# Attention, feed-forward and quantizer of an eight-core decoder kernel, regrouped

## What was changed

- Attention: of a head's four diagonal key tiles, tiles 1 and 3 share a step, and tile 2 shares a step with that of the next head. There are 544 steps, all with full 128x1024 exps.
- Quantizer: the squares go from ScalarE to GpSimd (`pool_qs`), and VectorE's four parts of a tile change their order. `QPACE` is stretched over 544 steps.
- Output projection: the residual has eight slots in place of four, two of them loaded during attention and four at its end.
- Feed-forward: two groups of 1024 tokens; a column block of gate and up weights is loaded once for both halves of 512 tokens. Gate and up use four pairs of banks (psA and psB), and the down projection of 1024 tokens runs as one block behind them.

```diff
 def dve_q(k, q, m):
     n, part = m // 4, m % 4
     if part == 0 and n < NQ:
-        dve_qa(k, q, n)
-    elif part == 1 and n < NQ:
+        dve_qmax(k, q, n)
+    elif part == 1 and n:
+        dve_qt(k, q, n - 1)
+    elif part == 2 and n < NQ:
+        dve_qscale(k, q, n)
         dve_qy(k, q, n)
-    elif part == 2 and n:
-        dve_qt(k, q, n - 1)
     elif part == 3 and n:
         dve_qq(k, q, n - 1)
...
-def act_qs(k, q, n):
+def pool_qs(k, q, n):
     W = q_width(k, n)
-    k.se.wait_ge(q.y, n + 1)
+    y = k.QLD[:, n % 3, 0:W]
+    k.ge.wait_ge(q.y, n + 1)
     if n >= 3:
-        k.se.wait_ge(q.tr[n % 3], 32 * (n // 3))
-    k.se.activation(k.QS2[:, n % 3, 0:W], k.QLD[:, n % 3, 0:W], AF.Square).then_inc(q.sq, 1)
+        k.ge.wait_ge(q.tr[n % 3], 32 * (n // 3))
+    k.ge.tensor_tensor(k.QS2[:, n % 3, 0:W], y, y, op=ALU.mult).then_inc(q.sq, 1)
 def pool_qf(k, q, n):
     W = q_width(k, n)
     sq = blocks(k.QS2[:, n % 3, 0:W])
+    if n + 1 < NQ:
+        pool_qs(k, q, n + 1)
     k.ge.wait_ge(q.b, n + 1)
     k.ge.tensor_tensor(sq, sq, per_block(k.QTS[:, n % 3, 0:W // 16], W), op=ALU.mult).then_inc(q.out, 1)
...
+def unit0(c, h):
+    kinds = [("full", kt) for kt in range(4 * c)] + [("d0", 4 * c), ("d31", 4 * c + 3)]
+    return kinds + [("d2", 4 * c + 2)] if h % 2 == 0 else kinds
...
+        if st.kind == "d31":
+            t.matmul(bank[:, 0:128], keys, k.QP[r, h, q + 384:q + 512], start=True, stop=False, tile_position=(64 * j, 0))
+        elif st.kind == "d2":
+            mm = t.matmul(bank.rearrange("p (a b) -> p a b", a=2), keys, k.QP[r, h:h + 2, q + 256:q + 512],
+                          start=True, stop=False, tile_position=(64 * j, 0))
+        else:
+            mm = t.matmul(bank, keys, k.QP[r, h, q:q + 512], start=True, stop=st.kind == "full",
+                          tile_position=(64 * j, 0))
+    if st.kind == "d31":
         for j in range(2):
...
+def blocks0(st):
+    c, h, kt = st.c, st.h, st.kt
+    if st.kind == "d31":
+        return [(h, kt, 0, 3)] + [(h, kt - 2, b, b) for b in range(1, 4)]
+    if st.kind == "d2":
+        return [(h, kt, 0, 2), (h, kt, 1, 3), (h + 1, kt, 2, 2), (h + 1, kt, 3, 3)]
+    return [(h, kt, b, b) for b in range(4)]
...
-        e.activation(k.U0[:, i % 4, :, off:512], k.psA[:, b:b + 2, off:512], AF.Exp).then_inc(s.ex, 1)
-        if k.qs < NQ and pace(max(i - 4, 0)) >= 4 * k.qs + 3:
-            act_qs(k, k.q, k.qs)
-            k.qs += 1
...
-QPACE = ((0, 0), (64, 3), (192, 28), (384, 78), (640, 156))
+NS0 = UNIT_END[-1]
+QPACE = ((0, 0), (40, 3), (144, 30), (312, 86), (NS0, 160))
...
+def sp_wo_load(k, j):
+    if j == 0:
+        k.sy.wait_ge(k.s_att.ms, 12)
+    elif j == 2:
+        k.sy.wait_ge(k.s_att.sc, len(steps0()))
+    elif j == 6:
+        k.sy.wait_ge(k.s_att.ms, 16)
+    elif j >= 8:
+        k.sy.wait_ge(k.st[j // 2 % 4], 32)
+    k.sy.dma_start(out=xwo(k, j), in_=k.xr[:, j, :].rearrange("p (a b) -> p a b", a=4)).then_inc(k.ld4[j // 2 % 4], 16)
...
+def gu_pair(k, n):
+    return (k.psB if n % 4 < 2 else k.psA)[:, 2 * (n % 2):2 * (n % 2) + 2, :]
+
+
+def ffn_group(g):
+    return g // 12, g % 12 // 2, g % 2
+
+
+def pool_ffn_load(k, s, n):
+    oc, w = n % 6, OCS[n % 6]
     for i, src in enumerate(("wqgT_s", "wquT_s")):
-        k.ge.dma_start(out=k.WGU[:, g % 2, i, :, 0:w], in_=k.h[src][oc][:, :, 0:w]).then_inc(s.w[g % 2], 16)
+        k.ge.dma_start(out=k.WGU[:, n % 2, i, :, 0:w], in_=k.h[src][oc][:, :, 0:w]).then_inc(s.w[n % 2], 16)
 def pool_ffn(k, s):
     g_ = k.ge
     pool_ffn_load(k, s, 1)
     for g in range(24):
-        if g < 22:
+        if g % 2 and g < 21:
             g_.wait_ge(s.gu, 4 * g + 4)
-            pool_ffn_load(k, s, g + 2)
...
+def pe_ffn_down(k, s, jg):
+    t = k.te
+    t.wait_ge(s.wd, 16 * 6)
+    t.wait_ge(s.tr[0], TR0 + 16 * (6 * jg + 5))
+    t.wait_ge(s.h, 48 * jg + 46)
+    for d in range(4):
+        pe_down(k, s, jg, d, 0, 20)
+    t.wait_ge(s.tr[0], TR0 + 16 * (6 * jg + 6))
+    for d in range(4):
+        pe_down(k, s, jg, d, 20, 22).then_inc(s.dm, 1)
+    t.wait_ge(s.h, 48 * jg + 48)
+    for d in range(4, 16):
+        if d == 8:
+            t.wait_ge(s.tr[1], TR0 + 16 * (6 * jg + 6))
+        if d >= 8:
+            t.wait_ge(s.dn, 16 * jg + d - 3)
+        pe_down(k, s, jg, d, 0, 22).then_inc(s.dm, 1)
...
+            if n == 0:
+                t.wait_ge(k.s_att.oe, 64)
+            elif n == 2:
+                t.wait_ge(k.s_wo.add, 16)
+            elif n == 48:
+                t.wait_ge(s.dn, 4)
+            elif n == 50:
+                t.wait_ge(s.dn, 16)
+            if n >= 4:
+                t.wait_ge(s.h, n - 3)
...
-            if jg and i in DOWN:
-                d = 8 * (jg - 1) + DOWN.index(i)
-                if i == DOWN[0]:
-                    t.wait_ge(s.wd, 16 * 6)
-                    t.wait_ge(s.tr[0], TR0 + 16 * 3 * jg)
-                    t.wait_ge(s.tr[1], TR0 + 16 * 3 * jg)
-                if d >= 4:
-                    t.wait_ge(s.dn, d - 3)
-                pe_down(k, s, d, k.psB[:, d % 4, :], 0, 22).then_inc(s.dm, 1)
...
+def dve_ffn_x1(k, s, jg):
+    for part in range(4):
+        dve_ffn_q(k, s, 12 * jg + 11, part)
+    for d in range(16 * jg, 16 * jg + 8):
+        dve_down_add(k, s, d)
+    dve_x1_stat(k, s, 2 * jg)
+    dve_x1_norm(k, s, 2 * jg)
+    for d in range(16 * jg + 8, 16 * jg + 16):
+        dve_down_add(k, s, d)
```

More of the change, by code:

```diff
@@ L3 @@
 from contextlib import ExitStack
+from itertools import accumulate
 import numpy as np
@@ L353, in dve_qa, with dve_qscale @@
     dve_block_max(k, t, d)
+def dve_qscale(k, q, n):
+    v = k.ve
+    j, W = k.qt[n][0], q_width(k, n)
+    t, r = k.QTS[:, n % 3, 0:W // 16], k.QR[:, n % 2, 0:W // 16]
     v.drain()
@@ L448, in sp_q @@
         sp_qload(k, q, n)
-    for n in range(quants(640)):
+    for n in range(quants(NS0)):
         for c in range(1, 4):
@@ L452, in sp_q @@
                 sp_y0(k, s, c - 1)
+                if c == 3:
+                    sp_wo_load(k, 0)
+                    sp_wo_load(k, 1)
         sp_qload(k, q, n + 3)
@@ L663, in sp_proj @@
     sy.wait_ge(s.zr, 64)
[L669 to L676, removed]
-def steps0():
[L680 to L685, removed]
+Step = namedtuple("Step", "c h n kind kt")
@@ L688, in unit_end @@
+def unit0(c, h):
+    kinds = [("full", kt) for kt in range(4 * c)] + [("d0", 4 * c), ("d31", 4 * c + 3)]
+    return kinds + [("d2", 4 * c + 2)] if h % 2 == 0 else kinds
+def steps0():
+    return [Step(c, h, n, kind, kt) for c in range(4) for h in range(16) for n, (kind, kt) in enumerate(unit0(c, h))]
+UNIT_END = tuple(accumulate(len(unit0(c, h)) for c in range(4) for h in range(16)))
 def unit_end(c, h):
-    return 16 * 2 * c * (c + 1) + (h + 1) * (4 * c + 4)
+    return UNIT_END[16 * c + h]
@@ L692, in pe_s0 @@
 def pe_s0(k, s, i, st):
     t = k.te
-    c, h, n, kt, off = st
-    cols = slice(512 * c + off, 512 * c + 512)
-    diag = kt >= 4 * c
+    c, h, kt = st.c, st.h, st.kt
     if i >= 2:
         t.wait_ge(s.ex, i - 1)
+    q = 512 * c
     for j in range(2):
-        mm = t.matmul(k.psA[:, 2 * (i % 2) + j, off:512], k.KP[64 * j:64 * j + 64, h // 4, 128 * kt:128 * kt + 128],
-                      k.QP[64 * j:64 * j + 64, h, cols], start=True, stop=not diag, tile_position=(64 * j, 0))
-    if diag:
-        for j in range(2):
-            mm = t.matmul(k.psA[:, 2 * (i % 2) + j, off:off + 128], k.idb[:], k.NEGM[:], start=False, stop=True)
@@ new lines, in pe_s0 @@
+    if st.kind == "d31":
+        for j in range(2):
+            t.matmul(k.psA[:, 2 * (i % 2) + j, 128:512], k.KP[64 * j:64 * j + 64, h // 4, 128 * kt - 256:128 * kt - 128],
+                     k.QP[64 * j:64 * j + 64, h, q + 128:q + 512], start=False, stop=False, tile_position=(64 * j, 0))
+    if st.kind != "full":
+        two = k.NEGM.unsqueeze(1).broadcast_to((128, 2, 128))
+        for j in range(2):
+            bank = k.psA[:, 2 * (i % 2) + j, :]
+            if st.kind == "d0":
+                mm = t.matmul(bank[:, 0:128], k.idb[:], k.NEGM, start=False, stop=True)
+            elif st.kind == "d31":
+                mm = t.matmul(bank[:, 0:256].rearrange("p (a b) -> p a b", a=2), k.idb[:], two, start=False, stop=True)
+            else:
+                mm = t.matmul(bank.rearrange("p (a b) -> p a b", a=2)[:, :, 0:128], k.idb[:], two, start=False, stop=True)
@@ L708, in pe_pv0 @@
+    mm.then_inc(s.sc, 1)
+def blocks0(st):
+    c, h, kt = st.c, st.h, st.kt
+    if st.kind == "d31":
[3 more added lines that the diff above has]
+    return [(h, kt, b, b) for b in range(4)]
 def pe_pv0(k, s, i, st):
     t = k.te
-    c, h, n, kt, off = st
+    c, h = st.c, st.h
+    t.wait_ge(s.ex, i + 1)
     m = 16 * c + h
-    t.wait_ge(s.ex, i + 1)
@@ L713, in pe_pv0 @@
-    if n == 0 and m >= 2:
+    if st.n == 0 and h % 2 == 0 and m >= 2:
         t.wait_ge(s.oe, m - 1)
+    if st.kind == "d2" and m >= 1:
+        t.wait_ge(s.oe, m)
     for j in range(2):
-        for b in range(off // 128, 4):
```

(164 more changed lines are left out.)

38 lines of the change are left out of this document (15 added, 23 removed).

## The program it belongs to

```python
# layer 0, attention: 16 heads, 4 kv heads, head dim 64 split into two halves of 32, rope, causal
s1 = einsum('bhqd,bhkd->bhqk', q1, k1) * scale ; s2 likewise from q2, k2
y  = (softmax(s1) - lam * softmax(s2)) @ v        # 2048 x 2048 per head
y  = y / rms(y) * rms_weight ; x1 = x + y @ Wout.T
# layer 0, feed-forward, FP4: blocks of 16 along the last dim
def fp4_quant_dequant(x):
    scale = max(max(abs(xb)) / 6.0, 1e-12)
    return GRID[searchsorted(MID, abs(xb / scale))] * sign(xb) * scale
h = silu(fp4_linear(xn, w_gate)) * fp4_linear(xn, w_up)    # 1024 -> 2816
x1 = x1 + fp4_linear(h, w_down)                             # 2816 -> 1024
# layer 1: a linear attention (theta, phi, g), then two layers of windowed attention and a gated MLP
```

## The kernel as it stood

| what | us |
|---|---|
| measured, median of 3 (lowest, highest) | 3089.96 (3086.97, 3179.67) |
| the profiled execution: its time / its span | 3089.6 / 3088.0 |
| PE busy over the span | 2647.2 (86%) |
| VectorE (DVE) busy | 1649.0 (53%) |
| ScalarE (ACT) busy | 1444.0 (47%) |
| GpSimd (POOL) busy | 366.6 (12%) |

### Its profile

How to read it: one execution, slowest core, us unless ns; L and a number is a source line. 1 busy time by engine, 2 the same in 40 slices (tenths; PEclk the granted TensorE clock), 3 DMA queues, 4 the chain that set the end, 5 groups by cost and what they waited for, 6 DMA issues and landing times.

```text
span 3088.0 us, 47446 instructions; the slowest of 8 cores (3071.4 to 3088.0 us)
## 1 busy us (share of the span) xinstructions
PE 2647.2 (86%) x17140; PEld 1314.5 (43%) x17320; DVE 1649.0 (53%) x1934; ACT 1444.0 (47%) x1876; POOL 366.6 (12%) x258
## 2 busy tenths in 40 slices
PE   3987778777766789989899886999999886999998
PEld 2444444444432344444444442444444452444444
DVE  7856998898973666766446443221214635221223
ACT  5778899999940222221247855110105875110110
POOL 0000223223231221212100000000000000000000
PEclk9977887877888899999999898999999998999999
DMA  7320437656669666675653003422443012430434
GB/s 188 62 75 24 95 94 157 147 138 150 163 191 249 162 169 144 150 177 101 145 84 57 13 18 62 75 45 35 75 79 56 8 22 41 77 64 14 76 92 157
DMA packets 328497, 303.33 MB, mean 98 GB/s; under 512 B 261968, under 2 KB 270416, under 8 KB 323152
## 3 DMA queue, kind: packets, MB, share of 16 engines
q1 hardware_dynamic: 289952, 180.74, 24.6%
q0 software_dynamic: 38320, 119.55, 19.1%
HBM read 275.46 MB, written 42.47 MB: 103 GB/s over the span
## 4 chain that ended last, share of the span: by engine, by line
PE 63%; ACT 15%; issue 6%; DMA 5%; DVE 5%; DVEq 2%; SPq 1%; POOL 1%; ACTq 1%; POOLq 0%
PE psA L1735 19%; PE psB L1756 10%; ACT ARENA L757 7%; PE psA L700 5%; PE psB L1054 4%; PE psA L1498 3%; DMA ARENA<-wquT_s 3%; PE psB L717 3%; PE psA L1072 3%; ACT ARENA L1649 3%; PE psA L1075 3%; PE psA L1702 2%; PE psA L1511 2%; PE psA L569 2%; PE psA L704 1%
## 5 line engine op out<-in xcount | busy, mean ns | idle before, releaser
L1735 PE MATMUL psA<-QBUF,ARENA 128*128 128x512 bf16 x2696 | 597.1, 381 | 23.5 <-DVE ARENA L1884 20.3
L757 ACT ACTIVATE ARENA<-psA 128x1024 bf16<-128x1024 f32 (+3 forms) x640 | 542.3, 897 | 73.9 <-PE psA L704 34.4
L1735 PEld LDWEIGHTS psA<-QBUF,ARENA 128*128 128x128 bf16 x2752 | 270.1, 98 | 350.6 <-issue 30.4
L700 PE MATMUL psA<-ARENA 64*128 64x512 bf16 (+3 forms) x1280 | 275.6, 421 | 158.5 <-ACT ARENA L757 144.9
L1828 ACT ACTIVATE ARENA<-psA,B1GC 128x512 bf16<-128x512 f32 x168 | 115.2, 687 | 612.0 <-PE psA L1735 612.0
L1884 DVE SCALAR_TENSOR_TENSOR ARENA<-psA,B1AC,ARENA 128x512 bf16<-128x512 f32 (+1 forms) x176 | 131.9, 750 | 476.9 <-ACT ARENA L1828 468.2
L1756 PE MATMUL psB<-ARENA 128*128 128x512 bf16 x1382 | 305.0, 379 | 1.4
L717 PE MATMUL psB<-ARENA 128*128 128x65 bf16 x4352 | 286.1, 213 | 1.2 <-ACT ARENA L757 0.6
L717 PEld LDWEIGHTS psB<-ARENA 128*128 128x128 bf16 x4352 | 218.0, 110 | 115.5 <-issue 115.5
L1072 PE MATMUL psA<-ARENA 128*128 128x512 bf16 (+1 forms) x750 | 178.6, 381 | 69.6 <-DMA ARENA<-wquT_s 55.7
L418 POOL TENSOR_TENSOR ARENA<-ARENA,QBUF 128x2048 bf16<-128x2048 bf16 (+1 forms) x42 | 151.4, 3606 | 626.7 <-DVE ARENA L391 626.7
(11 more groups left out here) (288 smaller groups left out, 3617.2 us busy)
## 6 DMA issues: line engine op xcount, KB each, us to landing
ARENA<-w POOLq DMA_DIRECT2D x84, 512.0 KB, 5.1
ARENA<-wqgT_s POOLq DMA_DIRECT2D x20, 1024.0 KB, 5.9
ARENA<-wquT_s POOLq DMA_DIRECT2D x20, 1024.0 KB, 10.2
ARENA<-x_in SPq DMA_DIRECT2D x32, 512.0 KB, 7.8
x_s<-ARENA SPq DMA_DIRECT2D x32, 512.0 KB, 5.6
ARENA<-x_s SPq DMA_DIRECT2D x32, 512.0 KB, 4.6
QBUF<-wg SPq DMA_DIRECT2D x22, 512.0 KB, 4.6
QBUF<-wu SPq DMA_DIRECT2D x22, 512.0 KB, 4.1
```

What stands on the lines that cost most here:

```text
L700: mm = t.matmul(k.psA[:, 2 * (i % 2) + j, off:512], k.KP[64 * j:64 * j + 64, h // 4, 128 * kt:128 * kt + 128], k.QP[64 * j:64 * j + 64, h, ...
L757: e.activation(k.U0[:, i % 4, :, off:512], k.psA[:, b:b + 2, off:512], AF.Exp).then_inc(s.ex, 1)
L1735: mm = t.matmul(k.psA[:, 2 * (st % 2) + ag, :], k.W1S[:, n % 4, ag, ic, :], k.XH[:, ic, c:c + 512], start=(ic == 0), stop=(ic == 7))
```

## Forecast, written ahead of the run

The prediction took VectorE to become attention's limit and to bound the feed-forward's gate and up groups as much as PE. Gains of 50 (attention), 20 (projection) and 80 us (feed-forward) made 150, giving 2940 us, between 2885 and 3000.

## Timing with the edit

The kernel needs nearly the same time, 0.5% more.

The changed kernel took 3103.6 us (median of 5 runs, 3102.47 to 3105.49), the kernel before 3089.96 us beside it. The ratio is 1.005, with a 95% interval of 1.003 to 1.007: slower by half a per cent where 150 us less were forecast.

What follows compares the result with a forecast made beforehand.

Steps and rivals of the forecast that it cites:

- The step: Attention: GpSimd's scaling of 3.67 us and a square taken at the same size fit, as a tile comes every 13 us or more.
- the sum for attention: Attention: ScalarE needs some 580 us of 690; VectorE keeps its passes and becomes the limit; 50 us less.
- VectorE as the limit: Attention: VectorE, busy 89% of the late part, keeps all its passes, gets one more tile and becomes the limit.
- the 640 us: Attention: the time forecast for the stage, taken down by 50 us from 690.
- 20 us less: Output projection: early residual loads in eight slots take away about 20 of the 26 us in which PE is not busy.
- 80 us less: Feed-forward: weights loaded half as often, with twice the time to land, bring 500 us in place of 582.
- The mis-sized term: Feed-forward, gate and up: 22 full groups' worth at 15 us, 330 us, bound by VectorE as much as by PE.
- 19 for all seams: Feed-forward: 19 us for seams, added to 330 us of groups and 151 us of down projection.
- the 500 forecast: Feed-forward: 330 us of groups, 151 of down projection and 19 of seams.
- 582 us: Feed-forward: the time before the change that the forecast of 500 us was set against, for a gain of 80.
- strongest counter-case: Attention and feed-forward: slow squares add 3 us or more per tile, PE and VectorE wait by turns; about 3095 us; within 2%: 0.06.

## Afterwards

### Why the prediction was wrong

**The main cause.** The squares that moved to GpSimd hold off VectorE's passes with two operands in SBUF, and these passes hold off the squares. VectorE, close behind ScalarE in the kernel before, thereby became the limit of attention, and what the squares cost it exceeds what they freed on ScalarE. With the squares back on ScalarE, in VectorE's old order and with all else of the change in place, the kernel took 3024.5 to 3035.5 us against 3103.6 as changed (0.979 and 1.005 of the kernel before); attention fell from 721.2 to 669.2 us and the projection from 98.7 to 72.2. On the kernel before, the squares on GpSimd alone cost 2.1% (1.6 to 2.6): attention grew from 690.0 to 730.2 us, with VectorE busy 387 of 401 us in its late part, where it had been 320 of 360.

**Where the forecast failed.** The step was: GpSimd has two operations of about 3.7 us for each tile, the square and the scaling, and a tile comes every 13 us or more, so that fits. It weighed GpSimd's own time and, in the sum for attention, put what its instructions do to VectorE's at nothing. The size of the square was right: 3.60 us when nothing stands in its way, beside 3.67 for the scaling; and GpSimd, busy 227 of 393 us of late attention, did have the room. But four wide passes of VectorE make up 9.15 us of each tile: the block maximum, a multiplication, and the third and fourth pass, which combine a value and its square. Three of them have two operands in SBUF; only the block maximum, of 2.28 us, has one. Two GpSimd instructions of 3.6 us can't hide under that. In the changed kernel VectorE's third pass took up to 5.68 us for its 2.28, and averaged 3.58; the last pass of a head's evacuation averaged 1.66 us where it was 0.86 with the squares on ScalarE. These two account for most of VectorE's busy time over the span rising from 1664 us with the squares on ScalarE to 1746 as changed: 49 us for 38 third passes and 51 for 64 evacuations, less 28 us for small instructions that the new order takes out of the scaling's way. On top come 12.8 us in which VectorE stood waiting for a square.

The Trainium skill, "SBUF — State Buffer", section "Who interferes with whom", calls the port pair that DVE and GpSimd share an exclusive lock, says that a DVE instruction with two SBUF inputs contends with a GpSimd instruction that reads SBUF, and that issue order decides who blocks. The trace of the changed kernel agrees: a third pass that began 0.14 us behind a scaling took 3.38 us longer than alone. The same section says that tensor_reduce never contends on trn2; the trace of the kernel before with the squares on GpSimd agrees, as the reduce kept its 2.28 us under a scaling.

**VectorE as the limit was right; the 640 us held only without the collision, and in part by luck.** The forecast had VectorE replace ScalarE as the limit and attention fall to 640 us. VectorE is busy 93% of late attention, held-off time included. With GpSimd's squares cut to 128 columns, the rest of them left out and nothing else altered, attention took 641.7 us, VectorE was busy 299 of 313 us in its late part, and the whole kernel took 3015 to 3018. But the 640 were not added up from VectorE's passes, and in that kernel two things that the forecast did not count cancel: the scaling still holds the third pass (3.06 us for 2.28), and a small tensor_scalar that it used to hold is mostly free (0.38 us where it was 1.34). With full squares on ScalarE the limit is shared: VectorE was busy 313 of 340 us, ScalarE 318, and attention took 669.2.

**The order of VectorE's parts is not the cause.** With the old order and the squares still on GpSimd the kernel took 3114.9 to 3123.0 us. The wait moved from the third pass (3.58 to 2.28 us) to the fourth (2.38 to 3.56 us).

**The projection.** Forecast were 20 us less, from residual loads that are early; it took 10 us more, and the loads are not what decides its start. TensorE begins at 912.8 us, and VectorE makes the first add only at 937.3, 24.5 us later, which costs TensorE up to 19.0 us in one wait: VectorE still has quantizer passes and two evacuations to do. In the kernel before that delay was 15.0 us, of which 10.8 were a wait for a residual load. With squares of 128 columns the delay was still 21.3 us and the stage took 89.4, no less than the 88.7 before, so the length of the squares can account for the loss but not for the gain that is missing; VectorE was the limit of attention there too and ended it behind TensorE. With the quantizer as before, where ScalarE was as busy as VectorE, the first add came 4 us after TensorE's start and the stage took 72.2 us: 16.5 less, near the forecast. The eight slots did not end the waits for residual loads; VectorE's fell from 37.0 to 25.4 us.

**The feed-forward.** Forecast were 80 us less; there were 28.7, from 555.9 to 527.2. The mechanism held: behind weight loads the gate matmuls now wait 6.4 us in all, where it was 55.7. Their two groups in the changed kernel show what is left, waits for VectorE (L1309):

```profile
L1163 PE MATMUL psA<-ARENA 128*128 128x512 bf16 (+1 forms) x377 | 84.4, 365 | 17.5 <-DVE QBUF L1309 17.1
L1163 PE MATMUL psB<-ARENA 128*128 128x512 bf16 (+1 forms) x377 | 84.2, 364 | 25.6 <-DVE QBUF L1309 18.9 <-DMA ARENA<-wquT_s 6.4
```

The mis-sized term is the gate and up phases, forecast at 15 us a group and 330 us together. They took 182.0 and 188.2 us, 40 more. The timeline of the changed kernel, VectorE over one such group:

```profile
1107.39 0.69 DVE L1309 TENSOR_TENSOR QBUF<-QBUF,psB 128x512 f32<-128x512 f32 x1 [0.79 <-ACT QBUF L1219]
1108.17 2.29 DVE L314 TENSOR_REDUCE qib<-QBUF 128x128 f32<-128x2048 f32 x1
...
1112.42 2.29 DVE L1244 TENSOR_TENSOR QBUF<-QBUF 128x2048 f32<-128x2048 f32 x1
1114.63 0.68 DVE L1309 TENSOR_TENSOR QBUF<-QBUF,psA 128x512 f32<-128x512 f32 x1
1116.87 2.29 DVE L1247 SCALAR_TENSOR_TENSOR QBUF<-QBUF 128x2048 f32<-128x2048 bf16 x1 [1.56 <-ACT QBUF L1178]
...
1122.94 0.69 DVE L1309 TENSOR_TENSOR QBUF<-QBUF,psB 128x512 f32<-128x512 f32 x1 [0.79 <-ACT QBUF L1219]
```

From one group's first multiply to the next is 15.55 us, and 2.35 of that are two waits of VectorE for ScalarE: 1.56 for the square of what VectorE has just written, 0.79 for a silu that waits for VectorE's fourth pass. The 0.55 us above the forecast's 15 make 12 us over its 22 groups; the other 28 lie at the start of each phase, in single groups that took up to 18.8 us, and in a half-wide group of each phase that took 14.8 us where the forecast counts half a group. With the feed-forward squares cut to 128 columns a group took 13.95 us and the stage 500.3. The down phases, 76.5 and 80.5 us, came out near the forecast (151 us, and 19 for all seams), so the stage took 27 us more than the 500 forecast. The rest of the missing gain is the stage that the forecast compared with: it counted 582 us, to a point in layer 1's start, where from first matmul to first matmul the stage took 555.9, 26 less.

**The way out that was named.** The forecast did name squares that slow VectorE's passes as its strongest counter-case, at 3095 us, and gave it little weight (0.06 for a time within 2%). That its figure lies 9 us from the measured 3103.6 is in part luck: it counted 3 us or more on VectorE for each of 40 tiles, 120 us, and a feed-forward in which TensorE and VectorE wait in turn, where VectorE's busy time rose by 82 us and the feed-forward took 28.7 us less. The trace of the kernel before already held a sign. The small tensor_scalar behind the block maximum took about 0.23 us with GpSimd idle and 1.62 us or more in most of its instances, which began while GpSimd scaled; and the last pass of a head's evacuation, of 0.48 us, took up to 3.22 when it began beside a scaling. The lines are of the kernel before, with the shortest, median and longest time in ns:

```profile
L356 DVE TENSOR_SCALAR QBUF<-QBUF x34: 209/1625/2144, 415.1 to 941.0; 128x128 f32<-128x128 f32 x30, 128x96 f32<-128x96 f32 x4
L789 DVE SCALAR_TENSOR_TENSOR ARENA<-ARENA,LAMB x64: 483/485/3218, 198.2 to 881.8; 128x256 bf16<-128x256 f32 x64
```

### What to carry to other kernels

Work moved off one engine is free only if its new place does not touch the next limit: after a move, ask which engine becomes critical, and what the moved instruction does to that engine's passes, not only whether it fits in idle time. Before elementwise work goes to GpSimd, count how much of VectorE's time lies in passes that the trace shows untouched beside GpSimd (here the block maximum, and passes with one operand in PSUM); GpSimd instructions longer than those stretches make one of the two wait. Look for passes of one form whose longest time is far above their median: here 3.22 us beside 0.48 told of the collision before the change. When a stage is parted into phases, look for round trips of the new limiting engine through another (2.35 of 15.55 us here), and put independent work between the halves.

### What was not expected of the hardware

- Either side can lose nearly the other's whole instruction, and 0.1 us decides: the square took 5.64 us when it began 0.11 us behind a pass of 2.29, and 3.60 when not held off; a pass of 0.48 us took 2.87 behind a square.
- Passes with one operand in SBUF (block maximum, 2.28 us), or with one in SBUF and one in PSUM (0.69 us), were not held off; a small tensor_scalar with a single SBUF operand was (1.62 us beside a scaling, 0.23 without).
- The Trainium skill, "GPSIMD Engine Reference", section "Elementwise — side-by-side cycle accounting", has 4497 ns for a float32 tensor_tensor add of 2048 columns. The square here, a tile multiplied by itself with float32 in and bfloat16 out, took 3.60 us when not held off, which is less; for this form the measurement decides.
